# Fused FFN, attention, FFN: the weighted adds of gathered expert rows move from gpsimd to the vector engine, and gpsimd's row moves begin at earlier attention tiles

## What was changed

The vector engine adds the gathered rows of quads 2 and 3 of each group as `quad_stage`s in tiles 2 and 6 of the attention loops (gaps 2, 3 and 4, one choice in each), where gpsimd did it in tiles 0 to 2 and 4 to 6. Gpsimd's `add_choice` and its semaphore go. Its moves begin at tile 3 in the first loop and at tile 0 in the second (both at 5 before), so that 26 and 32 of the 48 moves lie inside the loops (22 and 22 before) and 22 and 16 follow them (26 and 26 before).

```diff
--- before.py
+++ after.py
@@ -230,7 +230,6 @@
         ys_stored = [sem(f"ys_stored{r}") for r in range(RING)]
         y_gathered = [sem(f"y_gathered{r}") for r in range(2)]
         norm_ready = sem("norm_ready")
-        choice_added = sem("choice_added")
         xa_ready = sem("xa_ready")
         group_norm_ready = sem("group_norm_ready")
         xa_transposed = sem("xa_transposed")
@@ -338,9 +337,7 @@
             return bank[7 if q != 1 and t >= EARLY else 6]
 
         MOVES = 2
-        MOVES_FROM = 5
-
-        POOL_ADDS = {at + k: (j, k) for at, j in ((0, 2), (4, 3)) for k in range(TOPK)}
+        MOVES_FROM = [3, 0]
 
         block = ctx.enter_context(nc.Block())
 
@@ -492,20 +489,6 @@
                                    v_aug[:, n % 2, :, :].unsqueeze(3).broadcast_to([P, HEADS, HA, HD]), ALU.mult
                                    ).then_inc(kv_ready, 1)
 
-            def add_choice(g, j, k):
-
-                n = g * QUADS + j
-                done = len(POOL_ADDS) * g + list(POOL_ADDS.values()).index((j, k))
-                if k == 0:
-                    pool.wait_ge(y_gathered[n % 2], 16 * 4 * TOPK * (n // 2 + 1))
-                    pool.wait_ge(shared_out_read, QUADS * GROUPS)
-                if done > 0:
-                    pool.wait_ge(choice_added, done)
-                a = g * GT + 4 * j
-                y = y_tok[:, a:a + 4, k, :]
-                link(pool.tensor_tensor(y, y, half_gate[:, a:a + 4, k:k + 1].broadcast_to([P, 4, D]), ALU.mult))
-                pool.tensor_tensor(x[:, a:a + 4, :], x[:, a:a + 4, :], y, ALU.add).then_inc(choice_added, 1)
-
             ROWS = GT * TOPK
             for move, q in ((scatter, 0), (scatter, 1), (gather, 0)):
                 for row in range(ROWS):
@@ -515,12 +498,10 @@
             for g, move, q in ((0, gather, 1), (1, scatter, GROUPS)):
                 for t in range(GT):
                     outer(g * GT + t)
-                    if t in POOL_ADDS:
-                        add_choice(g, *POOL_ADDS[t])
-                    if t >= MOVES_FROM:
-                        for row in range(MOVES * (t - MOVES_FROM), MOVES * (t - MOVES_FROM + 1)):
+                    if t >= MOVES_FROM[g]:
+                        for row in range(MOVES * (t - MOVES_FROM[g]), MOVES * (t - MOVES_FROM[g] + 1)):
                             move(q, row)
-                for row in range(MOVES * (GT - MOVES_FROM), ROWS):
+                for row in range(MOVES * (GT - MOVES_FROM[g]), ROWS):
                     move(q, row)
             for move, q in ((scatter, GROUPS + 1), (gather, GROUPS), (gather, GROUPS + 1)):
                 for row in range(ROWS):
@@ -1305,9 +1286,7 @@
             def quad_stage(g, j, k):
 
                 n = g * QUADS + j
-                if k == TOPK and (j, 0) in POOL_ADDS.values():
-                    dve.wait_ge(choice_added, len(POOL_ADDS) * g + list(POOL_ADDS.values()).index((j, k - 1)) + 1)
-                elif k > 0:
+                if k > 0:
                     dve.wait_ge(dve_step, quad_step[0])
                 if k == TOPK and n >= 1:
                     dve.wait_ge(norm_ready, n)
@@ -1355,9 +1334,9 @@
                         for i in range(QUADS_AHEAD, QUAD_STAGES):
                             quad_stage(g, 1, i)
                     for at, j in ((3, 2), (7, 3)):
-                        i = TOPK + 2 * (5 * (t - at) + k)
-                        for i in range(i, min(i + 2, QUAD_STAGES)):
-                            if i >= TOPK:
+                        i = 5 * (t - at) + k
+                        for i in (i + TOPK,) if i < 0 else range(TOPK + 2 * i, min(TOPK + 2 * i + 2, QUAD_STAGES)):
+                            if i >= 0:
                                 quad_stage(g, j, i)
                     i = 5 * (t - GT + 4) + k
                     if g == 0 and 0 <= i < QUAD_STAGES:
```

## The program it belongs to

```python
def _attn(x, qkv_w, qkv_b, out_w, out_b):          # 16 heads of 8
    q, k, v = split_heads(x @ qkv_w.T + qkv_b)
    q = relu(q) + 1e-6
    k = relu(k) + 1e-6
    kv = cumsum(einsum('bhld,bhle->bhlde', k, v), axis=2)
    k_cum = cumsum(k, axis=2)
    num = einsum('bhld,bhlde->bhle', q, kv)
    den = maximum(einsum('bhld,bhld->bhl', q, k_cum)[..., None], 1e-6)
    return merge_heads(num / den) @ out_w.T + out_b

def _ffn(x):                                       # 31 experts, top 3
    shared = gelu(x @ ws1 + bs1) @ ws2 + bs2
    vals, idx = top_k(softmax(x @ Wr + br), 3)
    routed = sum over the 3 chosen e of val_e * (gelu(x @ We1[e] + Be1[e]) @ We2[e] + Be2[e])
    return shared + routed + x

x = x + 0.5 * _ffn(layernorm(x))                   # x: (4, 1024, 128) float32
x = x + _attn(layernorm(x))
x = x + 0.5 * _ffn(layernorm(x))
```

## Baseline

| | |
|---|---|
| median of 3 runs | 669.31 us |
| the profiled execution's own time | 666.85 us |
| its span | 665.1 us |
| mean granted TensorE clock | 0.845 of full speed |
| busy: PE, vector (DVE), scalar (ACT), gpsimd (POOL) | 470.9, 471.3, 247.0, 484.9 us |
| chain of waits that ended last: POOL, DVE, PE, issue | 34%, 22%, 20%, 16% of the span |
| POOL in that chain: gathers (L478), scatters (L465), outer products (L491) | 19%, 13%, 3% |
| DVE adds of gathered rows (L1292) | 144, 41.8 us |
| POOL outer products (L491) | 32, 70.1 us, 2190 ns each |

### Profiler output for the unedited kernel

How to read it: one execution, slowest core, us unless ns; L and a number is a source line. 1 busy time by engine, 2 the same in 40 slices (tenths; PEclk the granted TensorE clock), 3 DMA queues, 4 the chain that set the end, 5 groups by cost and what they waited for, 6 DMA issues and landing times.

```text
span 665.1 us, 11416 instructions
## 1 busy us (share of the span) xinstructions
PE 470.9 (71%) x2877; PEld 372.1 (56%) x2877; DVE 471.3 (71%) x1598; ACT 247.0 (37%) x713; POOL 484.9 (73%) x465
## 2 busy tenths in 40 slices
PE   3938706992998697898757879974599579988000
PEld 3636606992898354564634445553489578976000
DVE  6893924673688499999887999978667345723951
ACT  3405103772576443242423233341166446643000
POOL 3077777777777767777778588887777777777773
PEclk9975866997899699898757999975699879999655
DMA  6999215994897200010110000011499579931431
GB/s 187 305 307 290 64 43 175 271 259 123 233 277 216 75 1 8 25 30 20 51 52 8 0 25 25 27 46 53 135 259 262 165 192 263 254 112 48 115 93 54
DMA packets 125871, 85.61 MB, mean 129 GB/s; under 512 B 10270, under 2 KB 117186, under 8 KB 125826
## 3 DMA queue, kind: packets, MB, share of 16 engines
q1 hardware_dynamic: 71938, 39.45, 20.3%
q0 software_dynamic: 12288, 25.19, 13.4%
q10 hardware_dynamic: 41600, 20.45, 11.0%
HBM read 39.70 MB, written 45.35 MB: 128 GB/s over the span
## 4 chain that ended last, share of the span: by engine, by line
POOL 34%; DVE 22%; PE 20%; issue 16%; DVEq 3%; DMA 3%; ACT 1%; POOLq 0%; ACTq 0%
POOL y_tok L478 19%; POOL xs_rows L465 13%; PE bank L908 6%; PE bank L895 5%; DVE hot_slots L1372 4%; DVE num_den L1376 4%; POOL w_ring L491 3%; PE bank L888 3%; PE bank L930 3%; DVEq L1242 2%; DVE den L1389 1%; DVE attn_o L1401 1%; DVE xsT L1258 1%; DVE group_stats L1036 1%; DVE x L1292 1%
## 5 line engine op out<-in xcount | busy, mean ns | idle before, releaser
L465 POOL DMA_INDIRECT xs_rows<-xn,slots x192 | 192.5, 1003 | 85.4 <-issue 55.4
L478 POOL DMA_INDIRECT y_tok<-ys_rows,slots x192 | 189.7, 988 | 56.9 <-issue 55.2
L647 ACT ACTIVATE hT<-bank,w_ring 128x128 f32<-128x128 f32 x312 | 92.0, 366 | 131.9 <-PE bank L908 127.6
L1252 DVE COPY w_ring<-experts 128x257 f32 x312 | 83.8, 312 | 37.1 <-issue 25.0
L1258 DVE COPY xsT<-bank 128x384 f32<-128x384 f32 x104 | 57.4, 551 | 61.0 <-PE bank L888 60.6
L908 PE MATMUL bank<-xsT,w_ring 128*128 128x128 f32 x624 | 94.3, 290 | 8.1 <-DVE xsT L1258 8.1
L888 PE MATMUL bank<-ident,xs_in 128*128 128x128 f32 x312 | 54.9, 290 | 53.5 <-DMA xs_in<-xs_rows 40.9
L908 PEld LDWEIGHTS bank<-xsT,w_ring 128*128 128x128 f32 x624 | 82.8, 202 | 13.4 <-DVE xsT L1258 13.1
L491 POOL TENSOR_TENSOR w_ring<-qk,v_aug 128x1152 f32<-128x1152 f32 x32 | 70.1, 2190 | 27.7 <-DVE hot_slots L1372 26.9
L895 PE MATMUL bank<-w_ring,hT 128*128 128x128 f32 x624 | 87.9, 277 | 1.2 <-ACT hT L647 1.2
L930 PE MATMUL bank<-w_ring,tri 128*128 128x360 f32 (+1 forms) x192 | 75.6, 533 | 16.2 <-POOL w_ring L491 15.8
(11 more groups left out here) (157 smaller groups left out, 727.3 us busy)
## 6 DMA issues: line engine op xcount, KB each, us to landing
xs_in<-xs_rows SPq DMA_DIRECT2D x104, 192.0 KB
ys_rows<-ys_out ACTq DMA_DIRECT2D x104, 192.0 KB
xs_rows<-ys_out SPq DMA_DIRECT2D x2, 4992.0 KB, 26.1
xs_rows<-xn,slots POOLq DMA_INDIRECT x192, 2.3
y_tok<-ys_rows,slots POOLq DMA_INDIRECT x192, 2.5
out_dram<-x SPq DMA_DIRECT2D x7, 256.0 KB, 2.4
x<-in_L_attn_x_dram SPq DMA_DIRECT2D x2, 512.0 KB, 4.4
out_dram<-x SPq DMA_DIRECT2D x4, 64.0 KB, 1.6
```

The costliest lines, as they stand in the source:

```text
L465: pool.indirect_dma_start(xs_rows[g], bass.IndirectOffsetOnAxis(slots[:, n, k:k + 1], 0), xn[:, n, :], None).then_inc(xs_scattered[g], 16)
L478: pool.indirect_dma_start(y_tok[:, g * GT + t, k, :], None, ys_rows[g], bass.IndirectOffsetOnAxis(slots[:, g * GT + t, k:k + 1], 0)).then_ ...
L647: ins = act.activation(hT[:, C % 2, u * P:(u + 1) * P], bank[2 + C % 2][:, u * P:(u + 1) * P], ACT.Gelu, bias=w_ring[:, C % RING, u, 2 * F ...
L1252: ins = dve.tensor_copy(w_ring[:, C % RING, u:u + 1, :], experts[:, bass.ds(e, 1), :])
```

## Timing with the edit

The kernel now needs 1.0% less time.

The changed kernel takes 661.88 us (median of 4 runs, 660.97 to 662.97) against 668.87 us before (667.07 to 671.64): 7.0 us less, ratio 0.9898 with a 95% interval from 0.9871 to 0.9926, that is 5 to 8.6 us. The two profiled executions, 666.85 us before and 662.26 us after, lie closer together (spans 665.1 and 660.5 us), because the profiled one of before was 2 us under its median; shifts read from the two traces are therefore a little smaller than the medians' difference.

The account below looks back on a forecast made before the run. Bound by the vector engine in attention and routing, then gpsimd's scatters and gathers. Shorter loops (0 to 2 us each) and 3 us between bring slots to 463; scatters start 471.2 - 463 = 8 us earlier: 661.5 us, between 656.5 and 667.5.

Parts of the forecast that it names:

- The waits beside gpsimd: Attention loops: vector operations wait beside gpsimd's six multiply-add pairs per loop, losing 8 to 9 us per loop.
- The price of the adds on the vector engine: Attention loops: 24 more adds per loop on the vector engine cost 7 us per loop; each loop still 0 to 2 us shorter.
- The earlier outer product of tile 16: Between the loops: four fewer gathers let it start before 350.08, ending vector engine waits of 1.84 us and two shorter: 3 us.
- Ten scatters inside the second loop: Second loop: ten more scatters, 12.6 us, go inside; gpsimd then waits for group 1's slots (463), so 8 us come through.
- The end: After the second loop: scatters, second experts and gathers follow as one chain, so the end moves by 8 us.
- The way to the other side: Delays stay because outer products cause them too; loops grow 5 to 6 us each, slots at 475, about 673 us; slower 0.06.

## Review

### Why the prediction was right

**Main cause.** With only the adds of quads 2 and 3 (tiles 8 to 15 of each group) moved from gpsimd to the vector engine, the kernel took 664.3 us against 668.8, which is 4.5 of the 7.0 us. They cost more on gpsimd than on the vector engine: without these adds on either engine the kernel took 653.7 us, so they cost 15.4 us on gpsimd and 10.6 us on the vector engine. On gpsimd they hold up the vector operations beside them, and they lengthen gpsimd's own in-order stream. The moves' earlier begin adds the other 2.4 us, and only because the adds are gone: with gpsimd keeping its adds, the earlier moves left the time where it was (669.8 us against 668.8, interval of the ratio 0.9999 to 1.0039).

**The waits beside gpsimd.** The prediction said that vector operations wait for gpsimd's multiply-add pairs, 8 to 9 us per loop, read from a maximum of 16 columns that took 1.60 us and a normalisation of 1.08 us. The waits and their size were right: in the changed kernel the two take 0.17 and 0.28 us, and what single vector operations take beyond the same operation elsewhere adds up to about 9 us in each loop of the trace before and to less than 0.5 us in each of the changed kernel. The reductions, the longest vector operation of a tile, took 1353 ns on average in both kernels, though an outer product ran beside most of them. The Trainium skill (SBUF — State Buffer, Who interferes with whom) says that the vector engine and gpsimd share a pair of ports as an exclusive lock, which a vector operation with two SBUF inputs contends for against a gpsimd operation that reads SBUF, and a reduction never. The normalisation, which has two inputs and was held, and the reductions, which were not, agree with it.

**Gpsimd's own stream.** The prediction put down the whole cost of the adds to these waits. It left out that in tiles 5 and 6 of each loop gpsimd itself is full. This is tile 5 of the kernel before, with the outer product of tile 6 behind it:

```profile
254.34 2.17 POOL L491 TENSOR_TENSOR w_ring<-qk,v_aug 128x1152 f32<-128x1152 f32 x1 [2.78 <-DVE hot_slots L1372]
256.47 1.05 POOL L506 TENSOR_TENSOR y_tok<-y_tok,half_gate 128x512 f32<-128x512 f32 x1
257.59 1.27 POOL L507 TENSOR_TENSOR x<-x,y_tok 128x512 f32<-128x512 f32 x1
259.01 0.98 POOL L478 DMA_INDIRECT y_tok<-ys_rows,slots  x1
260.29 0.95 POOL L478 DMA_INDIRECT y_tok<-ys_rows,slots  x1 [0.31 <-DVE hot_slots L1372]
261.27 2.18 POOL L491 TENSOR_TENSOR w_ring<-qk,v_aug 128x1152 f32<-128x1152 f32 x1
```

An outer product, a multiply-add pair and two moves fill the tile, and these four tiles take 6.9 to 7.0 us each, 4.6 to 4.7 without the adds. That is 9.3 of the 16.0 us by which the traces of the two loops shorten without them. Vector operations are held in these tiles too, by 3.8 us per loop, but had they not been, gpsimd's stream would have been as long (argued from its missing pauses). In tile 4 gpsimd had a pause of 2.78 us, and there the held operations (1.8 us) account for the whole lengthening, from 5.5 to 7.3 us. So both causes are seen in the trace; no run separates their shares of the 15.4 us.

**The price of the adds on the vector engine.** It was put at 7 us per loop, by their busy time. That term was too large: 10.6 us over both loops by the medians, and 6.7 and 5.6 us in the traces of the first and second loop. A tile with the three choices (a choice is one of a token's three gathered rows), 3.4 us of adds, got 2.8 us longer: each choice, put between two operations of which one needs the other's result, overlaps their ends and fills the pause between them, and costs 0.9 instead of 1.13 us. The loops were said to get 0 to 2 us shorter each. In the traces, with the adds alone moved, it is 1.1 us from tile 0 to 15 (86.4 to 85.4) and 2.7 us from tile 17 to 31 (77.6 to 74.9).

**The earlier outer product of tile 16.** Taken to be worth 3 us, because the vector engine waited 1.84 us and twice more for its sums. This step failed. With the adds moved, beginning the first loop's moves at tile 3 instead of 5 was worth 0.9 us (664.3 to 663.4, and 662.8 to 661.9), less than the intervals can hold apart from nothing. The waits did go, but the outer product, now at 344.08 us, ran into routing on the vector engine, where an operation of 0.18 us took 2.84, so routing ended at 352.8 us as before. Nor was its earlier start needed for the waits to go: with the adds alone moved it came at 351.68 us, the multiplications of tile 16 had no waits either, and routing was held instead, a multiplication of 1.53 us taking 4.21. The vector engine loses 2.7 us to this outer product in routing in both kernels, and 3.0 us in waits for its sums in the kernel before. This was read from the traces and not undone by a run of its own. A part of those waits was TensorE's. These are its sums for tile 16, before and in the changed kernel:

```profile
352.74 4.21 PE L930 MATMUL bank<-w_ring,tri 128*128 128x432 f32 x6 [3.52 <-POOL w_ring L491]
```

```profile
349.56 2.20 PE L911 MATMUL bank<-w_ring,tri 128*128 128x432 f32 x6
```

Before, TensorE had stood idle for 3.52 us and its granted clock was 0.51 (352.5 to 357 us), about the lower of its two levels (1.2 GHz). In the changed kernel other matmuls had run just ahead, and the granted clock was 1.00 (349.5 to 352 us), the upper one (2.4 GHz).

**Ten scatters inside the second loop.** The prediction said that not 12.6 us but only what the slots of group 1 allow would come through, gpsimd waiting for them. Right: gpsimd now stands idle for 10.05 us before the first of these scatters. The slots came 3.5 us earlier in the trace, not 5, for the reason above, and the scatters' start moved by 5.7 us (471.19 to 465.47), not 8. The first scatter behind the pause took 2.11 us where it had taken 0.96, which the prediction didn't count, so the second one came 4.6 us earlier. By itself this part was worth 1.5 us (664.3 to 662.8).

**The end.** It moves with the chain of scatters, second experts and gathers, as said: the first gather of the last FFN went from 532.25 to 528.10 us in the traces and the span from 665.1 to 660.5. That the forecast of 661.5 us met 661.9 is partly luck. Of its 8 us it drew 2 from the adds, 3 from the outer product and 3 from the scatters that no longer stand in the way; measured were 4.5, 0.9 and 1.5 us, errors that cancel. The way to the other side, delays that stay because the outer products cause them too, exists but between the loops only, where the traces show 2.7 us of it.

**What stays open.** The split of the 7.0 us rests on medians, and single traces show less of it: from the first outer product of the loops to the end the trace of the kernel before and that of the adds alone differ by 2.6 us, their medians by 4.5, and the trace of before and that of the changed kernel by 4.9, their medians by 7.0. The profiled execution of before was 2 us under its median and that of the adds alone 2.6 us over its own. In both splits the adds bring more than half, but two microseconds of their gain are seen in no trace.

### What to carry to other kernels

Where a vector operation of a few columns takes a microsecond and ends together with a gpsimd operation, the work on gpsimd isn't free: price it by the vector engine's losses beside it and by the tiles in which gpsimd has no pause left (here 15.4 us for 24 operations over both loops, 28 us busy), and compare with what the vector engine would need. Work put between dependent operations of the busy engine can cost less than its busy time (here 10.6 us for 13.5). Before counting on an in-order engine's shorter queue, look for the next wait that then ends last, here the slots, and for what its operations collide with at their new time, here routing.

### What the runs showed of the hardware that was not expected

- Which side waits when gpsimd and the vector engine overlap doesn't follow from the starts in the trace. Before the change the outer product of tile 16, recorded 0.96 us after a vector multiplication of 1302 elements, took 2.61 us instead of 2.17 and the multiplication its 1.53; with the adds alone moved it was recorded 0.64 us after the same multiplication, took 2.18 us, and the multiplication took 4.21.
- Losses add up over several gpsimd operations. With only the moves earlier, a 31-wide multiplication by a constant in routing took 3.54 us, through an outer product and the first half of a pair of adds:

```profile
347.33 3.54 DVE L1192 TENSOR_SCALAR run_base<-run_base 128x31 f32<-128x31 f32 x1
```

- The first scatter of a group took about 2.1 us in most places and the ones right behind it mostly 0.96: 2.13 at 35.36 us before, 2.14 and 2.11 in the changed kernel, each after a pause of gpsimd. A pause isn't needed: with the adds moved and only the second loop's moves begun earlier, the first scatter in that loop took 2.11 us right behind an outer product. And in the kernel before the first scatters took 1.03 us at 384.31, 34 us after the last gather and right behind a pair of adds, and 0.96 at 471.19, behind other scatters. What decides it is open.
